# Nine destination spans as dense adjacency pieces instead of seven, and gather lists of 12 tiles instead of 13

### What does this kernel compute?

```python
x = x + _L0_gnn_ref(h, src, dst, edge_type_2, ...)      # first layer, residual
h = jnp.maximum(_layernorm(x, axis=-1), 0.0)
# second layer: edge_row = src, edge_col = dst, edge_val = edge_weight
msg = edge_val[:, None] * feat_in[edge_col]
aggr = jax.ops.segment_sum(msg, edge_row, num_segments=feat_in.shape[0])
aggr = aggr + (1.0 + eps) * feat_in
h = jnp.maximum(aggr @ W1 + b1, 0.0) @ W2 + b2
h = jnp.maximum(h, 0.0)
mean = jnp.mean(h, axis=1, keepdims=True)
var = jnp.var(h, axis=1, keepdims=True) + 1e-10
x = x + (h - mean) * scale * jax.lax.rsqrt(var) + offset
```

### What does the change do?

The spans become nine (135 edge tiles), the lists hold the remaining 281 edge tiles in 12 tiles each (still 6 in the last): 294 in all. A list is now four chunks of three instead of five of three and two. The adjacency pieces of a node tile are built in thirds of three, in three PSUM banks, instead of in parts of four and three in two banks; the calls that build them are placed anew. The lists reach 18 tiles of `g_table` instead of 19. A scratch array (`self_all`) shares its memory with the adjacency pieces. `ctrl` grows by four words for the two more window starts. The diff, without that line:

```diff
@@ -15,11 +15,11 @@
 GROUP = 8
 LAG = 3
 
-CAP = 13
+CAP = 12
 LAST_CAP = 6
 SLOTS = 9
 SUPER = 16
-SPARSE = 311
+SPARSE = 281
 SPAN = 15
 FREE_RANKS = 1024.0
 WINDOW = 80
@@ -57,9 +57,9 @@
     PW = 2 * NT
     R = 2 * PW
     WIN = PW + 2
-    READY = 19
-    assert SPARSE + ND * SPAN == ET and NQ * 2 == NSS and SUPER == 2 * GROUP and R <= P and TO <= 512 and ND == 7
-    assert GROUP < SPAN <= 2 * GROUP and SPARSE // GROUP * GROUP == SUPER * (NSS - 1)
+    READY = 18
+    assert SPARSE + ND * SPAN == ET and NQ * 2 == NSS and SUPER == 2 * GROUP and R <= P and TO <= 512 and ND == 9
+    assert GROUP < SPAN <= 2 * GROUP
 
     ctx = ExitStack()
     with ctx:
...
@@ -193,9 +193,8 @@
         own_w = sb("own_w", [P, NT])
         l_adj = [e_mem[:, n * ND * P:(n + 1) * ND * P].rearrange("p (s n) -> p s n", s=ND) for n in range(2)]
         l_diag = [e_mem[:, 2 * ND * P + n * P:2 * ND * P + (n + 1) * P] for n in range(2)]
-        AT_SELF = 2 * ND * P + 2 * P
-        self_all = e_mem[:, AT_SELF:AT_SELF + NT * 2 * NGR].rearrange("p (v s) -> p v s", v=NT)
-        assert AT_SELF + NT * 2 * NGR <= max(EI + EW + EF, RING)
+        self_all = e_mem[:, 0:NT * 2 * NGR].rearrange("p (v s) -> p v s", v=NT)
+        assert NT * 2 * NGR <= 2 * ND * P and 2 * ND * P + 2 * P <= max(EI + EW + EF, RING)
 
         bst0 = sb("bst0", [P, 6])
         mv_of = sb("mv_of", [P, 2])
@@ -369,9 +368,9 @@
         NCHUNK = len(CHUNKS)
         CHUNK_END = [1 + max(c for c in range(NCHUNK) if CHUNKS[c][0] == v) for v in range(NT)]
         CHUNK_AT = [min(c for c in range(NCHUNK) if CHUNKS[c][0] == v) for v in range(NT)]
-        HALVES = ((0, 4), (4, ND))
+        THIRDS = ((0, 3), (3, 6), (6, ND))
         TILES_USED = [CHUNK_END[v] - CHUNK_AT[v] for v in range(NT)]
-        ROWS_DONE = [CHUNK_END[1] + 10] + [CHUNK_END[2 * p + 1] + 6 for p in range(1, (NT + 1) // 2 - 1)]
+        ROWS_DONE = [CHUNK_END[1] + 8] + [CHUNK_END[2 * p + 1] + 6 for p in range(1, (NT + 1) // 2 - 1)]
         IN_SLOT = [16 * sum(len(CHUNKS[m][1]) for m in range(c % 6, c + 1, 6)) for c in range(NCHUNK)]
 
         def slot_free(e, c):
@@ -837,9 +836,9 @@
 
             def adjacency_out(v, h):
 
-                a, b = HALVES[h]
-                act.wait_ge(l_built, 2 * v + h + 1)
-                act.copy(l_adj[v % 2][:, a:b, :].rearrange("p s n -> p (s n)"), bank[(6, 3)[h]][:, 0:(b - a) * P]).then_inc(l_adjout, 1)
+                a, b = THIRDS[h]
+                act.wait_ge(l_built, 3 * v + h + 1)
+                act.copy(l_adj[v % 2][:, a:b, :].rearrange("p s n -> p (s n)"), bank[(6, 3, 2)[h]][:, 0:(b - a) * P]).then_inc(l_adjout, 1)
 
             flag = flag_of(act)
             with act.If(flag < 1):
@@ -874,25 +873,24 @@
                 norm_row1(NT - 1)
                 copy_hT1(NT - 1)
                 g_rows(NT - 1)
-                for h in range(2):
+                for h in range(3):
                     adjacency_out(0, h)
-                for h in range(2):
+                for h in range(3):
                     adjacency_out(1, h)
                 relu_turned(0)
                 own_scale(2)
                 relu_turned(1)
                 for v in range(2, NT - 1):
                     adjacency_out(v, 0)
+                    if v % 2 == 0 and v > 2:
+                        relu_rows(v // 2 - 1)
+                    adjacency_out(v, 1)
+                    adjacency_out(v, 2)
                     if v == 2:
-                        adjacency_out(v, 1)
                         relu_rows(0)
-                    else:
-                        if v % 2 == 0:
-                            relu_rows(v // 2 - 1)
-                        adjacency_out(v, 1)
                     own_scale(v + 1)
                     if v == NT - 2:
-                        for h in range(2):
+                        for h in range(3):
                             adjacency_out(v + 1, h)
                     relu_turned(v)
                 relu_rows(NPT - 2)
@@ -1303,8 +1301,8 @@
 
             def pairs(v, h):
 
-                wait(dve, l_built, 2 * v + h - 1)
-                for n in range(*HALVES[h]):
+                wait(dve, l_built, 3 * v + h - 2)
+                for n in range(*THIRDS[h]):
                     dve.tensor_scalar(l_pair[:, n, 0, :], ramp, near_dst[:, n, v:v + 1], None, ALU.is_equal)
                     last = dve.tensor_scalar(l_pair[:, n, 1, :], ramp, near_src[:, n, v:v + 1], near[:, 1, n, v:v + 1], ALU.is_equal, ALU.mult)
                 last.then_inc(l_pairs, 1)
@@ -1411,29 +1409,31 @@
                 finish_scale(w)
                 own_part(w)
                 chunk_one_hot(5)
-                pairs(0, 0)
-                pairs(0, 1)
+                for h in range(3):
+                    pairs(0, h)
                 dve.wait_ge(s_nbias, NT)
                 for c in range(6, NCHUNK):
                     chunk_one_hot(c)
                     v = CHUNKS[c][0]
                     if c == CHUNK_AT[1] + 3:
-                        pairs(1, 0)
-                        pairs(1, 1)
-                    if v == 2 and 0 < c - CHUNK_AT[v] < 3:
-                        pairs(v, c - CHUNK_AT[v] - 1)
-                    if 2 < v < NT - 1 and c - CHUNK_AT[v] < 2:
-                        pairs(v, c - CHUNK_AT[v])
-                    if c == CHUNK_AT[NT - 2] + 3:
-                        pairs(NT - 1, 0)
-                        pairs(NT - 1, 1)
+                        for h in range(3):
+                            pairs(1, h)
+                    if 1 < v < NT - 1 and c == CHUNK_AT[v]:
+                        pairs(v, 0)
+                    if 1 < v < NT - 1 and c == CHUNK_AT[v] + 1:
+                        pairs(v, 1)
+                        pairs(v, 2)
+                    if c == CHUNK_AT[NT - 2] + 2:
+                        for h in range(3):
+                            pairs(NT - 1, h)
                     for p in range(NPT - 1):
                         if c == ROWS_DONE[p]:
                             row_stats(p)
                             centre(p)
                         if c == ROWS_DONE[p] + 5:
                             add_rows(p)
-                assert ROWS_DONE[NPT - 3] + 5 < NCHUNK <= ROWS_DONE[NPT - 2]
+                assert ROWS_DONE[NPT - 3] < NCHUNK <= ROWS_DONE[NPT - 3] + 5
+                add_rows(NPT - 3)
                 for p in range(NPT - 2, NPT):
                     row_stats(p)
                     centre(p)
@@ -1776,16 +1776,16 @@
 
             def build(v, h):
 
-                pe.wait_ge(l_pairs, 2 * v + h + 1)
-                wait(pe, l_adjout, 2 * v + h - 1)
-                a, b = HALVES[h]
+                pe.wait_ge(l_pairs, 3 * v + h + 1)
+                wait(pe, l_adjout, 3 * v + h - 2)
+                a, b = THIRDS[h]
                 for n in range(a, b):
-                    last = pe.matmul(bank[(6, 3)[h]][:, (n - a) * P:(n - a + 1) * P], l_pair[:, n, 0, :], l_pair[:, n, 1, :], start=True, stop=True)
+                    last = pe.matmul(bank[(6, 3, 2)[h]][:, (n - a) * P:(n - a + 1) * P], l_pair[:, n, 0, :], l_pair[:, n, 1, :], start=True, stop=True)
                 last.then_inc(l_built, 1)
 
             def dense(v):
 
-                pe.wait_ge(l_adjout, 2 * v + 2)
+                pe.wait_ge(l_adjout, 3 * v + 3)
                 if v == 0:
                     pe.wait_ge(l_win, 16 * ND)
                 for n in range(ND):
@@ -1857,25 +1857,23 @@
                 mlp2(w)
                 chunk(3)
                 mlp3(w)
-                chunk(4)
                 own_rows(1)
                 turn1(w)
-                chunk(5)
+                chunk(4)
                 g_product(w)
                 pe.wait_ge(s_tg, NT)
                 pe.wait_ge(s_x2, NT)
                 pe.wait_ge(s_xr, NT)
                 pe.wait_ge(s_grow, NT)
+                chunk(5)
+                for h in range(3):
+                    build(0, h)
                 chunk(6)
-                for h in range(2):
-                    build(0, h)
+                for h in range(3):
+                    build(1, h)
                 chunk(7)
-                chunk(8)
-                for h in range(2):
-                    build(1, h)
-                chunk(9)
                 dense(0)
-                assert CHUNK_AT[1] == 5 and CHUNK_AT[2] == 10
+                assert CHUNK_AT[1] == 4 and CHUNK_AT[2] == 8
                 for v in range(2, NT):
                     own_rows(v)
                     for c in range(CHUNK_AT[v], CHUNK_END[v]):
@@ -1886,23 +1884,26 @@
                         if v == 2:
                             if n == 0:
                                 dense(1)
-                            if 0 < n < 3:
-                                build(v, n - 1)
+                                build(v, 0)
+                            if n == 1:
+                                build(v, 1)
+                                build(v, 2)
+                                last_product(0)
```

(18 more changed lines are left out.)

### Where does the old version spend its time?

The page is one execution under the profiler, slowest core; times in us unless marked ns, Lnnn a source line. Parts: engine busy times, 40 slices in busy tenths (PEclk is TensorE's granted clock), DMA queues, the critical chain, the costliest instruction groups (busy, mean ns, idle before and its releaser), DMA issues.

```text
span 1123.6 us, 19463 instructions
## 1 busy us (share of the span) xinstructions
PE 967.6 (86%) x6859; PEld 888.9 (79%) x6859; DVE 628.5 (56%) x1873; ACT 235.8 (21%) x703; POOL 781.8 (70%) x932
## 2 busy tenths in 40 slices
PE   5999689898998998898999897789887787888886
PEld 4988567797998888898898786689777677777785
DVE  2476423856556655466576235577546656556643
ACT  3655400021221222222122121212101111111111
POOL 4424177677777777777777775676777777777774
PEclk9999855698988988999998897899889999888999
DMA  6311133233333333333333332343333333333332
GB/s 201 115 57 57 51 104 106 87 108 106 112 109 104 113 107 105 114 108 105 112 109 107 111 107 75 97 134 94 110 112 111 110 105 114 112 112 109 111 104 76
DMA packets 61471, 118.03 MB, mean 105 GB/s; under 512 B 13715, under 2 KB 37762, under 8 KB 61378
## 3 DMA queue, kind: packets, MB, share of 16 engines
q0 software_dynamic: 35232, 96.25, 29.1%
q1 hardware_dynamic: 25954, 20.28, 5.8%
q10 hardware_dynamic: 192, 0.27, 0.1%
HBM read 103.88 MB, written 12.88 MB: 104 GB/s over the span
## 4 chain that ended last, share of the span: by engine, by line
POOL 53%; PE 20%; issue 18%; DVE 3%; DMA 3%; SPq 2%; ACT 1%; ACTq 0%; DVEq 0%; POOLq 0%
POOL msgs L622 31%; POOL msgs L639 21%; PE bank L1635 4%; PE bank L1526 3%; PE bank L1518 3%; PE bank L1772 3%; POOL rstd L601 1%; PE bank L1793 1%; PE bank L1655 1%; POOL rstd L608 1%; DMA msg_table<-yrow 1%; PE bank L1708 1%; DMA msgs<-msg_table,gidx 1%; PE bank L1707 1%; PE bank L1783 1%
## 5 line engine op out<-in xcount | busy, mean ns | idle before, releaser
L622 POOL DMA_INDIRECT msgs<-msg_table,gidx x416 | 400.4, 962 | 145.9 <-issue 123.4
L639 POOL DMA_INDIRECT msgs<-g_table,got_i x318 | 307.7, 968 | 97.9 <-issue 92.9
L1635 PE MATMUL bank<-oh,msgs 128*128 128x80 f32 x1664 | 240.8, 307 | 36.9 <-DMA msgs<-msg_table,gidx 36.7
L1635 PEld LDWEIGHTS bank<-oh,msgs 128*128 128x128 f32 x1664 | 231.2, 222 | 46.1 <-DMA msgs<-msg_table,gidx 32.2
L1772 PE MATMUL bank<-oh,msgs 128*128 128x128 f32 x1272 | 176.5, 290 | 63.5 <-DMA msgs<-g_table,got_i 54.2
L1772 PEld LDWEIGHTS bank<-oh,msgs 128*128 128x128 f32 x1272 | 160.7, 201 | 78.2 <-issue 52.8
L1314 DVE TENSOR_SCALAR oh<-bank,got_s,got_w 128x128 f32<-128x128 f32 x318 | 109.2, 402 | 82.2 <-PE bank L1772 82.0
L1159 DVE TENSOR_TENSOR aggT<-aggT,bank 128x160 f32 x52 | 16.6, 319 | 152.8 <-PE bank L1635 152.7
L1308 DVE TENSOR_SCALAR shared<-bank,near_dst 128x128 f32<-128x128 f32 x175 | 60.1, 344 | 61.4 <-PE bank L1783 60.7
L1793 PE MATMUL bank<-e_mem,shared 128*128 128x128 f32 x700 | 88.6, 288 | 3.0 <-DMA shared<-g_table 3.0
L1655 PEld LDWEIGHTS bank<-aggT,ihT 128*128 128x128 f32 x600 | 83.4, 221 | 8.1 <-DVE aggT L1159 5.7
(11 more groups left out here) (278 smaller groups left out, 1209.0 us busy)
## 6 DMA issues: line engine op xcount, KB each, us to landing
msgs<-msg_table,gidx POOLq DMA_INDIRECT x416, 2.7
msg_table<-yrow SPq DMA_DIRECT2D x48, 128.0 KB
msgs<-g_table,got_i POOLq DMA_INDIRECT x318, 2.7
g_table<-aggT SPq DMA_DIRECT2D x25, 128.0 KB
out_dram<-ih_raw SPq DMA_DIRECT2D x12, 256.0 KB, 2.7
xr<-in_x_dram SPq DMA_DIRECT2D x1, 1792.0 KB
xr<-in_x_dram SPq DMA_DIRECT2D x1, 896.0 KB, 5.3
shared<-g_table SPq DMA_DIRECT2D x7, 128.0 KB, 2.3
```

The costliest lines, as they stand in the source:

```text
L622: pool.indirect_dma_start(msgs[:, b, j, :], None, msg_table, bass.IndirectOffsetOnAxis(ap=gidx[:, t:t + 1], axis=0)).then_inc(s_gathered[b ...
L639: pool.indirect_dma_start(slot_msg[:, 3 * (c % 6) + n, :], None, table, bass.IndirectOffsetOnAxis(ap=got_i[:, t:t + 1], axis=0)).then_inc( ...
L1635: last = pe.matmul(bank[b][:, k * P:k * P + width], msgs[:, b, j, k * P:(k + 1) * P], oh[:, b, j, 0:width], start=(j == 0), stop=(j == GRO ...
```

### What were the times without the change?

| what | value |
|---|---|
| time, median of 3 runs (range) | 1125.03 us (1124.18 to 1125.65) |
| profiled execution, its own time | 1125.38 us |
| its span | 1123.6 us |
| TensorE matmul busy | 967.6 us, 86% |
| GpSimd busy | 781.8 us, 70% |
| VectorE busy | 628.5 us, 56% |
| ScalarE busy | 235.8 us, 21% |
| gathers of the second layer (L639), first and last start | 678.5 and 1108.0 us |
| GpSimd before L639, idle for TensorE (L1772) | 5.0 us in 8 waits |
| TensorE idle for gathered rows, from 735 us on | 54.2 us in 40 waits |
| chain that ended last, GpSimd's share | 53% |

### Faster or slower?

The kernel now needs 0.62% less time.

The changed kernel took 1117.02 us (median of 7 runs, 1113.83 to 1122.28) against 1125.03 us (7 runs, 1121.02 to 1126.89): a ratio of 0.9938, 95% interval 0.9909 to 0.9967. It is faster by 8 us, not by the 21 us of the forecast, and lies above the range of 1097 to 1113 us. The profiled execution, at 1122.28 us with a span of 1120.5 us, is the slowest of the seven, so its trace accounts for a gain of 3.1 us in the span, not for 8. The runs of 1113.8 to 1115.2 us were granted a mean clock of 0.908 to 0.919, the profiled one 0.904.

A forecast was written before the change was run, and what follows sets the result against it. GpSimd's gathers were taken to bound the kernel from 679 us to the end. 30 us for gathers removed, less 5 at the start, 3 for clock dips and 1 for the last tile, gave 21 us: 1104 us, between 1097 and 1113.

The forecast's parts named there:

- The 30 us of gathers: Second layer, GpSimd: 24 gathers fewer, one per node tile, at 1.26 us each, take 30.2 us off the path.
- GpSimd bounds the layer and each gather costs 1.26 us: From 679 us to the end, GpSimd's 318 gathers set the pace: 0.97 us each plus 0.29 us of issue.
- TensorE keeps up with nine spans: Per node tile TensorE goes from 12.0 to about 12.9 us, staying below GpSimd's 15.1 us.
- The fear of a falling clock: Rival: TensorE's granted clock falls to about 0.75, a node tile takes 17.2 us, kernel about 1143 us; chance of slower 0.04.
- The 3 us put down for clock dips: TensorE's clock dips, with little slack to catch up, cost perhaps 3 us more.
- the start gives back some 5 us: Layer start: two more window loads (about 2 us) and longer first products and builds cost GpSimd some 5 us in slots.
- the last tile costs 1 us: End of the layer: the last node tile gives back 1 us of the gain.

### Why was the prediction wrong?

The forecast was 1104 us (1097 to 1113); measured were 1117.02 us against 1125.03 us before. The direction was right, the size not: 8 us of gain instead of 21.

**The main cause.** The 30 us of gathers that fell away were really on the path, but GpSimd got new waits at both ends of the second layer. In the traces it waits 9.1 us longer for slots behind the first dense product, 5.4 us longer for the first root of the row statistics, and 5.3 us, where it had waited for nothing, for a late root; 5.8 us more pass behind the last gather. That is 25.6 of 30.2 us in the profiled execution, the slowest of seven; in the median 22 are lost. Of the 5.8 us, 2.7 are longer waits for the last two roots and 3.1 stay unexplained. With only the order of two pieces of VectorE's work at chunk 94 exchanged, the late wait went and the kernel took 1112.68 us against 1121.82 us for the changed kernel beside it (6.8 us of this show in the traces). With the windows loaded early too (from fixed rows, not the spans' data, so this is no kernel to use) and the first root two chunks later, it took 1105.6 us. That this is about the forecast time is partly luck: these edits also take out the wait for the windows, which the kernel before had too (2.96 us), and GpSimd still waited 13.9 us at the start, where the kernel before waited 6.7. What the same edits would give the kernel before was not measured.

**That GpSimd bounds the layer and each gather costs 1.26 us: right.** GpSimd was busy 38.2 to 38.6 us in each of two stretches of 50 us that were compared, before and after, and between 800 and 1060 us it had no wait longer than the 0.3 us of issue.

**That TensorE keeps up with nine spans: right in the middle.** It did 371 records in 50 us instead of 309, and was still idle for gathered rows for 35.9 us in all. The fear of a falling clock was unfounded there: it was granted 1.00 from 760 to 1085 us. The 3 us put down for clock dips came at the two ends instead: the first dense product lost 2.9 us, and 12 records behind the late root 1.3 us. But from 752 to 784 us TensorE was never idle and GpSimd waited for it.

**That the start gives back some 5 us: the mis-sized term.** It gave back 14.5 us in the trace (slots from 3.6 to 12.7 us, first root from 3.1 to 8.5). The windows' data came 3.5 us later with two more of them, not 2. The first dense product took 7.04 us, not 4.0, at a granted clock of 0.72 and then 0.60, a mix of the levels 1.2 and 2.4 GHz, behind 3.2 us of idling. Together these two made the next slot come free 7.2 us later (751.88 instead of 744.70 us). With TensorE kept at work in that wait the product took 4.20 us, but in that one trace the clock had dipped and come back before, so that the idling brought the fall is possible and not shown. The page "TensorE: Matmul & The Clock Gate" of the Trainium skill, section "HAM oscillation — how this bites in real kernels", tells of such a pattern, a clock that falls when the engine waits for DMAs. The four traces with a wait of 3.15 to 3.21 us fit it; the kernel before waited 2.96 us at the same place and kept its full clock, and with the three edits together the clock fell to 0.66 just ahead of the first dense product without any wait for a window. And the first root was moved up to the chunk whose slot comes free just before the tile that it needs is done. Putting it back two chunks brought only 2 us in the trace, since TensorE was behind there.

**That the last tile costs 1 us: wrong.** It cost 5.3 us ahead of the last gather and 5.8 us behind it. A wait of 5.26 us came from an order that the diff shows: the pairs of the last node tile and the statistics of row pair 10 now meet at chunk 94; the pairs come first and wait for builds, and the statistics stand behind them. The forecast added up durations for each engine and did not ask which calls now share a chunk number. Behind the last gather the last root waited 5.91 us instead of 5.01, as much longer as the last dense product (4.18 us instead of 3.29), and the root before it 4.81 us instead of 3.01.

**What stays open.** From the issue of the last store to the end of the span the kernel before took 4.5 us, the changed kernel and each variation of it 7.6 us. The store's last packet moved 3.7 us after its issue in both, so the 3.1 us lie behind the data (0.8 us to the end of the span before, 3.9 us after). Nothing in the traces says what passes there, and no run tried to find out. Nor do the runs settle why one and the same kernel spreads over 7 us: traces of the changed kernel and its variations differ by some 5 us ahead of the first dense product, with the clock between 0.74 and 0.93 from 680 to 720 us. The 5 us that the median gained beyond the profiled execution are not accounted for either.

### What carries over to other kernels?

When the work per step shrinks, everything that is placed by a step's number moves against the rest: list for each engine, in program order, what shares a step now, and ask of each wait who stands behind it. A bottleneck engine can lose as much to one small operation that waits in its queue (5.26 us here) as to four gathers of 1.26 us. Slack in the steady part says nothing of the hand-over between stages, where a slow engine still has a backlog; add that up by itself.

### What was unexpected of the hardware?

A dense product of 36 records took 4.18 to 4.20 us at full clock and 7.01 to 7.07 us right behind a wait of 3.2 us in all four traces where TensorE stood idle there; there the wait and the slow product together cost 6 us. The kernel before kept its clock behind 2.96 us of idling (28 records in 3.36 us).

A gather of 128 rows of 1 KB took 2.8 us from issue to landing, in the changed kernel's page. By the page "DMA: Bandwidth & Descriptors" of the Trainium skill, section "Anatomy of one DMA — SWDGE (gpsimd) path", most of the time of such a small transfer is a fixed cost; its formula gives an estimate of 2.3 us for 128 KB, and the trace, at 2.8 us, is somewhat above. This latency was hidden by the six chunks in flight, except where GpSimd had just been held: behind the late root TensorE stood idle for 4.49 us, and its next 12 records took 2.90 us instead of 1.58.
